# A vision-tower layer on one core: patch embedding in six steps, rank inputs with features in rows, and a new order of the streams

## What was changed

The patch embedding contracts 768 values. Before, 48 rows (channel by pixel row) with the lower and the upper eight pixel columns in two blocks made eight steps of 112 rows, one row of which carried the bias. After, all 128 rows hold pixels, six steps do it, and the bias is a bf16 matmul in three parts. Channel 2 is loaded a second time, shifted by eight columns, and three small VectorE copies replace one.

The rank inputs are computed with the 128 features in rows and tokens in columns; the weights of the experts are transposed, spread over the features by a matmul with a 0/1 matrix `sel`, and multiplied in that layout. The gate's logits are eight columns and are read from PSUM. The initial fills move from VectorE to GpSimd, and the lists of all engines are put in another order. The causal mask of pass 1 is as before.

```diff
 def load_x(n, b, c):          # c = 0..3 now, 4 DMAs for an image
...
-                pool.dma_start(xb[PATCH * c:PATCH * (c + 1), b, :, :], img[c]).then_inc(x_in[b].sem, 16)
+                skip = QH if c == CHANNELS else 0
+                pool.dma_start(xb[PATCH * c:PATCH * (c + 1), b, :, 0:IMG - skip],
+                               img[min(c, 2), :, :, skip:IMG]).then_inc(x_in[b].sem, 16)
 def patch(n, b, a, *held):
...
-                for q in range(QH):
-                    mm = pe.matmul(ps[0:HALF, 6 + b, a * D:(a + 1) * D],
-                                   xb[:, b, 7 * a:7 * a + 7, q:q + PATCH * (GRID - 1) + 1:PATCH],
-                                   w1_s[:, q, :], start=(q == 0), stop=(q == QH - 1))
+                dst = ps[0:HALF, 6 + b, a * D:(a + 1) * D]
+                pe.matmul(dst, ones_b[:, :], b1_s[:, :], start=True, stop=False)
+                for q in range(STEPS):
+                    mm = pe.matmul(dst, xb[:, b, 7 * a:7 * a + 7, q:q + PATCH * (GRID - 1) + 1:PATCH],
+                                   w1_s[:, q, :], start=False, stop=(q == STEPS - 1))
-            def gate(n, b, *held):
...
-                for a in range(2):
-                    cols = image_cols(b, a * TR, (a + 1) * TR)
-                    dst = ps[0:TR, 6 + b, 256 * a:256 * a + ER + EXPERTS]
-                    pe.matmul(dst, nT2[0:FC, 0, cols], wgl_s[0:FC, 0, :], start=True, stop=False)
-                    mm = pe.matmul(dst, nT2[0:FC + 1, 1, cols], wgl_s[0:FC + 1, 1, :], start=False, stop=True)
+            def gate(n, *held):
...
+                for t in range(4):
+                    cols = slice(t * TR, (t + 1) * TR)
+                    dst = ps[0:TR, 6, t * EXPERTS:(t + 1) * EXPERTS]
+                    pe.matmul(dst, nT2[0:FC, 0, cols], wgl_s[0:FC, 0, ER:], start=True, stop=False)
+                    mm = pe.matmul(dst, nT2[0:FC + 1, 1, cols], wgl_s[0:FC + 1, 1, ER:], start=False, stop=True)
+            def expert_in(n, *held):
...
+                pe.matmul(ps[0:ER, 7, 0:PT], wgl_s[0:FC, 0, 0:ER], nT2[0:FC, 0, :], start=True, stop=False)
+                pe.matmul(ps[0:ER, 7, 0:PT], wgl_s[0:FC + 1, 1, 0:ER], nT2[0:FC + 1, 1, :],
+                          start=False, stop=True).then_inc(hA_mm.sem, 1)
+            def spread_comb(n, *held):
+                pe.wait_ge(combT_copied.sem, combT_copied.at(n, 1))
...
+                pe.matmul(ps[0:ER, 5, 0:PT], sel_s[:, :], combT[:, :], start=True, stop=True).then_inc(sel_mm.sem, 1)
 def turn_hw(n, *held):
...
                 for t in range(4):
-                    pe.transpose(ps[0:ER, 4, t * TR:(t + 1) * TR], hw[:, t, :], id_s[0:TR, 0:TR])
-                    mm = pe.transpose(ps[0:1 + EXPERTS, 5, t * TR:(t + 1) * TR], comb[:, t, :], id_s[0:TR, 0:TR])
+                    mm = pe.transpose(ps[0:1 + EXPERTS, 4, t * TR:(t + 1) * TR], comb[:, t, :], id_s[0:TR, 0:TR])
 def qk2(n, m):                # v2 waits in the same way
...
-                    pe.wait_ge(hwT_copied.sem, hwT_copied.at(n, 2))
+                    pe.wait_ge(hw_done.sem, hw_done.at(n, 1))
+            def weigh(n):         # VectorE
+                dve.wait_ge(sel_mm.sem, sel_mm.at(n, 1))
+                dve.wait_ge(hA_copied.sem, hA_copied.at(n, 1))
+                dve.wait_ge(combT_copied.sem, combT_copied.at(n, 2))
...
+                dve.tensor_tensor(hwT[:, :], ps[0:ER, 5, 0:PT], hA[:, :], ALU.mult).then_inc(hw_done.sem, 1)
 TensorE's list for a loop turn, around the maxima of image 1 in pass 2 of the first attention:
...
                     pass2(0, i1, 0, 1, 1, ((max_done[0], i1, 12),))
-                    turn_max(0, i1, 1, ((av_copied[1], i_1, 6), (mT_copied[0], i1, 1),))
...
                     pass2(0, i1, 2, 0, 0, ((exp_done[0], i1, 3),))
```

More of the change, by code:

```diff
@@ L45 @@
 XR = CHANNELS * PATCH
-SHIFT = 64
+STEPS = 6
 EXPERTS, RANK = 8, 16
@@ L116, in vit_tower @@
         ps = ctx.enter_context(nc.psum_tensor("ps", [128, 8, 512], F32))
-        w1_s = sb("w1_s", [SHIFT + XR, QH, D])
+        w1_s = sb("w1_s", [128, STEPS, D])
+        b1_s = sb("b1_s", [65, D], BF16)
+        ones_b = sb("ones_b", [65, HALF], BF16)
+        b1_f = sb("b1_f", [1, D])
+        b1_t = sb("b1_t", [1, 3, D], BF16)
         w2_s = sb("w2_s", [FC + 2, 2, D])
@@ L182, in vit_tower @@
         weights_in = cnt("weights_in", 0)
-        bias_row = cnt("bias_row", 0)
+        b1_in = cnt("b1_in", 0)
+        b1_cut = cnt("b1_cut", 0)
+        ones_set = cnt("ones_set", 0)
         init_done = cnt("init_done", 0)
         wait_held = cnt("wait_held", 0)
-        x_in = [cnt(f"x_in{b}", CHANNELS * 16) for b in range(2)]
+        x_in = [cnt(f"x_in{b}", (CHANNELS + 1) * 16) for b in range(2)]
         x_copied = [cnt(f"x_copied{b}", 1) for b in range(2)]
@@ L226, in vit_tower @@
         n2T_copied = cnt("n2T_copied", 2)
-        gate_mm = cnt("gate_mm", 2)
-        gate_copied = cnt("gate_copied", 2)
+        gate_mm = cnt("gate_mm", 1)
+        hA_mm = cnt("hA_mm", 1)
+        hA_copied = cnt("hA_copied", 1)
+        combT_copied = cnt("combT_copied", 2)
+        sel_mm = cnt("sel_mm", 1)
         kept = cnt2("kept", 1)
@@ L459, in body @@
                 i3 = i + 3
+                if live(i0):
+                    cut_mid(1, i0, 2)
+                    cut_lo(1, i0, 2)
                 if live(i3):
@@ L480, in body @@
                     zero(i1, 2, 1)
+                    zero(i1, 3, 0)
+                    zero(i1, 3, 1)
                 if live(i2):
@@ L517, in body @@
                     cut_lo(1, i1, 1)
-                    cut_mid(1, i1, 2)
-                    cut_lo(1, i1, 2)
             for i in range(-3, LOOP_FROM):
                 body(i)
+                if i == -3:
+                    fills = [(gT[:, :, :], 0.0), (V[0][:, :, :, :], 0.0), (V[1][:, :, :, :], 0.0),
+                             (mx[:, :, :, :], 0.0), (comb[:, :, :], 1.0), (O[0][:, :, :], 1.0), (O[1][:, :, :], 1.0),
+                             (lg[:, :, :], 0.0), (Ks[0][SR:SR + PARTS, :, :], 1.0), (Ks[1][SR:SR + PARTS, :, :], 1.0),
+                             (nT2[:, :, :], 1.0), (P[:, :, :], 0.0),
+                             (V[0][:, :, :, HD:HD + 1], 1.0), (V[1][:, :, :, HD:HD + 1], 1.0),
+                             (packed[0][:, :, :], 1.0), (packed[1][:, :, :], 1.0)]
+                    assert len(fills) == N_INIT
+                    for k, (dst, value) in enumerate(fills):
+                        pool.memset(dst, value).then_inc(init_done.sem, 1)
+                        pool.wait_ge(init_done.sem, k + 1)
             with pool.Fori(LOOP_FROM, LOOP_TO) as i:
@@ L754, in body @@
                 i2 = i + 2
-                i3 = i + 3
+                if live(i1):
+                    pass1(0, i1, 10, 0, ((max_done[0], i1, 9),))
                 if live(i2):
+                    patch(i2, 0, 0, ((rest_done[1], i0, 3), (rest_done[0], i1, 3),))
                     patch(i2, 0, 1)
+                if live(i1):
+                    pass1(0, i1, 11, 1, ((max_done[0], i1, 10),))
                 if live(i_1):
-                    av(1, i_1, 5, ((mT_copied[0], i1, 1), (hwT_copied, i0, 2), (av_copied[1], i_1, 4),))
+                    av(1, i_1, 4, ((combT_copied, i0, 2), (av_copied[1], i_1, 3),))
@@ L766, in body @@
+                if live(i2):
                     turn_h0(i2, 0)
+                    patch(i2, 1, 1)
+                if live(i_1):
+                    av(1, i_1, 5, ((mT_copied[0], i1, 2), (hw_done, i0, 1), (av_copied[1], i_1, 4),))
                 if live(i1):
                     pass2(0, i1, 1, 0, 0, ((exp_done[0], i1, 1),))
-                if live(i2):
-                    patch(i2, 1, 1)
+                    pass2(0, i1, 1, 1, 1, ((exp_done[0], i1, 2),))
+                    av(0, i1, 0, ((av_copied[1], i_1, 5), (combT_copied, i0, 2),))
@@ new lines, in body @@
+                if live(i2):
+                    second(i2, 0, ((v_copied[1], i0, 1), (gelu_done, i2, 2),))
+                if live(i1):
+                    pass2(0, i1, 3, 1, 1, ((exp_done[0], i1, 6),))
+                    av(0, i1, 2, ((av_copied[0], i1, 1),))
+                    pass2(0, i1, 4, 0, 0, ((exp_done[0], i1, 7),))
+                    pass2(0, i1, 4, 1, 1, ((exp_done[0], i1, 8),))
+                    av(0, i1, 3, ((av_copied[0], i1, 2),))
+                    pass2(0, i1, 5, 0, 0, ((exp_done[0], i1, 9),))
@@ L821, in body @@
                 if live(i0):
-                    pass1(1, i0, 9, 1, ((max_done[1], i0, 8),))
-                    pass1(1, i0, 10, 0, ((max_done[1], i0, 9),))
+                    pass1(1, i0, 5, 1, ((max_done[1], i0, 4),))
+                    pass1(1, i0, 6, 0, ((max_done[1], i0, 5),))
                 if live(i2):
                     qk1(i2, 0, ((added[1], i_1, 1), (n1T_copied, i2, 1),))
+                    qk1(i2, 1, ((n1T_copied, i2, 2),))
                 if live(i0):
-                    pass2(1, i0, 0, 0, 1, ((max_done[1], i0, 10),))
-                    pass1(1, i0, 11, 0, ((max_done[1], i0, 11),))
```

(185 more changed lines are left out.)

248 lines of the change are left out of this document (98 added, 150 removed).

## The program it belongs to

```python
# x: (128, 3, 224, 224) f32;  D = 192, 12 heads of 16, 196 patches + 1 class token
h = patchify16(x) @ W1 + b1                      # 768 -> 192
h = gelu(layernorm(h) * ln_w + ln_b) @ W2 + b2
h = concat([cls_tok, h])                         # 197 tokens
h = h + causal_attention(layernorm(h))           # 12 heads, wq wk wv wo
n = layernorm(h)
probs   = softmax(n @ Wg.T + bg)                 # 8 experts
combine = top2(probs)                            # zero for the other six
hw      = (einsum('td,erd->ter', n, A) + ba) * combine[:, :, None]   # rank 16 -> 128 features
qkv     = n @ Wqkv.T + bqkv + 2 * (einsum('ter,eor->to', hw, Bm) + combine @ bb)
h = h + attention(qkv) @ Wproj.T + bproj         # not causal
```

## The kernel as it stood

| what | value |
|---|---|
| median of 3 runs | 4974.27 us (4966.73 to 4984.15) |
| the profiled execution | 4980.65 us, span 4979.0 us |
| TensorE matmul busy | 4620.7 us (93%) |
| TensorE weight load busy | 3756.8 us (75%) |
| VectorE, ScalarE, GpSimd busy | 62%, 48%, 38% |
| patch matmuls (L541) | 4096 records, which is 32 matmuls for a pair, two records each |
| mean granted TensorE clock | 0.977 of full speed |
| first matmul | at 33.69 us, after VectorE's copy of patch columns (L1268) |

### Its profile

The page is one execution under the profiler, slowest core; times in us unless marked ns, Lnnn a source line. Parts: engine busy times, 40 slices in busy tenths (PEclk is TensorE's granted clock), DMA queues, the critical chain, the costliest instruction groups (busy, mean ns, idle before and its releaser), DMA issues. The chain is left out here.

```text
span 4979.0 us, 127158 instructions
## 1 busy us (share of the span) xinstructions
PE 4620.7 (93%) x41344; PEld 3756.8 (75%) x41344; DVE 3096.4 (62%) x7253; ACT 2408.9 (48%) x4414; POOL 1868.4 (38%) x2948
## 2 busy tenths in 40 slices
PE   5899999999999999999999999999999999999996
PEld 4677777777777777777777777777777777777774
DVE  4556666666666666666656656656666666666653
ACT  1444544544544544554554555445445455455452
POOL 2333443443433433433433433433333434333331
PEclk8899999999999999999999999999999999999997
DMA  3344444444544544544544544554444444444431
GB/s 65 67 87 89 86 86 88 88 85 87 89 84 86 89 85 86 88 87 84 89 87 85 89 87 84 89 88 80 88 90 81 88 89 84 87 89 86 86 80 41
DMA packets 504371, 419.97 MB, mean 84 GB/s; under 512 B 115646, under 2 KB 485445, under 8 KB 504318
## 3 DMA queue, kind: packets, MB, share of 16 engines
q1 hardware_dynamic: 468798, 337.86, 32.7%
q0 software_dynamic: 24576, 77.09, 12.7%
q10 hardware_dynamic: 10944, 4.33, 0.5%
HBM read 118.61 MB, written 21.80 MB: 28 GB/s over the span
## 5 line engine op out<-in xcount | busy, mean ns | idle before, releaser
L1185 DVE TENSOR_REDUCE mx<-ps 98x4 f32<-98x788 f32 (+2 forms) x1536 | 1288.1, 870 | 579.9 <-PE ps L695 575.8
L990 ACT ACTIVATE P<-ps 99x788 f32<-99x788 f32 (+2 forms) x1536 | 1082.2, 742 | 218.9 <-PE ps L722 195.2
L541 PE MATMUL ps<-w_s,xb 112*98 112x192 f32 x4096 | 774.2, 343 | 34.1 <-DVE xb L1268 33.7
L722 PE MATMUL ps<-Qs,Ks 99*99 99x197 bf16 (+2 forms) x6144 | 665.8, 245 | 134.9 <-DMA Qs<-mT 97.7
L695 PE MATMUL ps<-Ks,Qs 96*98 96x197 bf16 (+2 forms) x6144 | 738.2, 243 | 54.1 <-DVE mx L1185 30.8
L722 PEld LDWEIGHTS ps<-Qs,Ks 99*99 99x99 bf16 (+1 forms) x6144 | 534.5, 127 | 329.5 <-issue 205.9
L413 POOL CAST parts<-rest 128x396 bf16<-128x396 f32 x384 | 197.7, 515 | 1544.4 <-DVE rest L1178 1544.4
L541 PEld LDWEIGHTS ps<-w_s,xb 112*98 112x98 f32 x4096 | 721.7, 258 | 59.5 <-issue 53.3
L695 PEld LDWEIGHTS ps<-Ks,Qs 96*99 96x99 bf16 (+1 forms) x6144 | 550.9, 126 | 132.6 <-DVE mx L1185 80.5
L743 PE MATMUL ps<-P,V 128*32 128x197 f32 x12288 | 614.9, 318 | 37.6 <-POOL P L450 33.9
L980 ACT ACTIVATE O<-ps 128x197 f32<-128x197 f32 x768 | 258.2, 336 | 636.1 <-PE ps L743 626.6
(11 more groups left out here) (99 smaller groups left out, 6539.7 us busy)
## 6 DMA issues: line engine op xcount, KB each, us to landing
Qs<-parts SPq DMA_DIRECT2D x768, 99.0 KB, 3.3
Ks<-parts SPq DMA_DIRECT2D x768, 99.0 KB, 3.5
xb<-in_x POOLq DMA_DIRECT2D x384, 196.0 KB, 7.3
Qs<-parts SPq DMA_DIRECT2D x768, 49.5 KB, 2.7
Ks<-parts SPq DMA_DIRECT2D x768, 49.5 KB, 2.3
packed<-O SPq DMA_DIRECT2D x512, 74.2 KB, 2.7
spread<-inv_dram SPq DMA_DIRECT2D x512, 74.2 KB, 2.3
out<-outb SPq DMA_DIRECT2D x256, 73.5 KB
```

The lines of the kernel that those rows point to most:

```text
L541: mm = pe.matmul(ps[0:HALF, 6 + b, a * D:(a + 1) * D], xb[:, b, 7 * a:7 * a + 7, q:q + PATCH * (GRID - 1) + 1:PATCH], w1_s[:, q, :], start ...
L722: mm = pe.matmul(ps[0:r, 2 * z + h // 2, c0 + lo:c0 + TOK], Ks[s][0:SR + PARTS, hd, tile_cols(2 * b + a)], Qs[s][0:SR + PARTS, hd, image_c ...
L990: nc.scalar.activation(dst, score_slot(z, ROWS[a], lo, TOK - lo), ACT.Exp, scale=SCALE).then_inc(exp_done[s].sem, 1)
L1185: dve.tensor_reduce(mx[0:ROWS[a], b, a, GH * g:GH * (g + 1)].rearrange("p (k h) -> p k h", k=2), score_slot(z, ROWS[a], 0, keys), AX_X, AL ...
```

## Timing with the edit

The edit hardly moved the run time (+0.38%).

The kernel after the change takes 4990.64 us (median of 20 runs, 4980.07 to 5005.55), the kernel before 4971.72 us (20 runs). The ratio is 1.0038, with a 95% interval of 1.0029 to 1.0047: slower by 0.4%, where 1.8% faster was forecast.

A forecast was written before the change was run, and what follows sets the result against it. The prediction took TensorE to bound the kernel: 106 us less work in 64 pairs and some 10 us from the opening, against 26 us of new waiting, sum about 90 us, giving 4885 us, between 4785 and 4985.

The forecast's parts named there:

- The copies of patch columns and the fourth load per image fall on engines with room: VectorE copies and the image load added by the change: claimed to fall on engines with room; no time was added.
- What is taken off TensorE comes off the time: Whole kernel: TensorE, busy 1470.28 of 1554 us, sets the time, so its savings count unless the new order makes waits.
- The strongest way to the other side: Maxima's DMA wait, one patch call less ahead: with the expert chain 2.2 us a pair, about 5005 us; slower 0.14.
- savings of 106 and 10 us: TensorE's work falls about 1.65 us a pair, 106 us in 64 pairs; the opening gives some 10 us.
- The patches, 2.55 us saved a turn: Patch embedding: six matmuls instead of eight in four tiles save 2.9 us a pair; bias matmuls return 0.35 us.
- The gate, 0.9 us added a turn: Gate 2.0 us a pair before; after, 1.2 us plus 2.0 us for three fp32 matmuls, less 0.3 us of transposes.
- New waiting of 0.4 us a turn for the longer expert chain: From chosen experts to q and k (transpose, copy, spread, multiply): 0.4 us of new waiting a pair, 26 us.
- The opening should give some 10 us: Kernel start, 33.69 us before the first matmul: the change should save some 10 us there.

## Looking back

### Why the prediction failed

The prediction was 4885 us, faster, and the kernel became slower: 4990.64 instead of 4971.72 us. **The main cause is the traffic of the fourth image load.** With that load cut to one of its 14 rows and nothing else changed in issues, copies or TensorE's work, the kernel took 4891.6 us. So 99 us is lost to some 23 MB of loads (101.88 MB against 78.87), more than the 80 us that the rest of the change gains (4971.72 less 4891.6). The six steps alone don't give these 80 us: in the kernel before, six of the eight patch steps without a further load gained nothing (4970.45 us).

*"The copies of patch columns and the fourth load per image fall on engines with room."* This is the step that failed: the prediction put the cost of the fourth load at nothing, and it is 99 us. The DMA engines are at 0.48 of their time in the steady stretch before the change, and this average hides where the load falls. The loads of the next pair start when a patch call frees their buffer, together with the last stacks of queries and keys, and in that part of a turn the DMA engines were full for some 16 us already (shares of 0.83, 1.02, 1.19 and 0.97 in four times 4 us). The DMA of the row maxima, 13.9 KB, is issued in the same microseconds, and TensorE can't go on with pass 2, the scores with these maxima subtracted, before it lands. With the full fourth load it held TensorE for 40.0 us in 1554 us, with the load cut for 4.5 us, in the same order of calls. A fourth load by itself, in the kernel before, cost 197 us. From the maxima's issue to the release of TensorE it is 9.19 us before and 9.18 us after (medians over the turns in which TensorE waited), 7.54 us with the load cut and 10.64 us with the fourth load alone in the kernel before: the other parts of the change bring the landing some 1.6 us nearer (by which of them is open), and the fourth load takes that back.

*What is taken off TensorE comes off the time.* It did not, where the work stands ahead of a wait for a DMA and the clock falls behind that wait. The kernel before with two of eight patch steps left out, 2.7 us less work in a turn by the traces, took 4970.45 us, which is no change; with the steps left out for the second image alone it was 45 us slower. Of the 2.7 us, 1.34 us came back as idle time and about 1.3 us as time at 1.2 GHz (3.60 instead of 0.99 us a turn). TensorE's share of 93% counted work that lay beside the landing of a DMA. The idle time that the prediction read, 4.2 us in a pair of 77.7 us, is a small misreading: the 1554 us hold 20.7 turns of 75.13 us, not twenty, and a turn has 3.9 us of gaps.

*The strongest way to the other side.* The prediction named this wait, with 5005 us as its price (4999 by its own terms: 2.2 us in 64 pairs against savings of 106 and 10 us), but gave the new order as the reason: one patch call less ahead of it. TensorE had almost as much to do between the maxima's issue and the wait as before, 7.29 against 7.46 us, since the second attention's v now stands there. The order stayed when the load was cut, and the wait was all but gone. So the place was right and the cause was not.

*The patches, 2.55 us saved a turn.* Right: by the distances of the records 11.49 us fell to 8.68 + 0.35 for the bias, 2.46 us less.

*The gate, 0.9 us added a turn.* Mis-sized: from 2.74 us (gate 2.04, transposes 0.70) to 4.14 us (gate 1.42, rank inputs 1.45, spread 0.93, transposes 0.34), 1.40 us more. The eight-column matmuls of the gate were put at 1.2 us, the rank inputs at 1.34 us, and the spread matmul, with 9 rows, at 0.67.

*New waiting of 0.4 us a turn for the longer expert chain.* Mis-sized: at the chain's end TensorE's weight loads waited 0.26 us a turn for VectorE's product (5.3 us in 20.7 turns), of which 0.06 us shows as a gap between matmuls. Idle time as a whole rose by 1.14 us, in other places: of it the maxima's DMA is 0.34 (40.0 against 32.9 us in 20.7 turns). More stands before pass 1, the first making of the scores, for VectorE's maxima (0.56 to 1.07 us a turn), before the transposes of the patches (0.13 to 0.48), and before the second attention's v (0 to 0.32); other waits shrank. The time at 1.2 GHz rose from 0.99 to 1.37 us. In sum, by these traces: 1.00 us less work, 1.14 us more idle time, 0.19 us more for the clock, 0.33 us more a turn. That is the balance against the kernel before, in whose order that wait stood too; against the same kernel with the fourth load cut, the load's price is 1.20 us of idle time and 0.38 us for the clock. That this kernel, with 4891.6 us, comes so near to the forecast of 4885 is partly luck: it has 1.04 us less work a turn instead of 1.65, but no new idle time instead of 0.4 us, and 0.37 us less at 1.2 GHz, which no term of the sum had, and nothing of the 10 us forecast for the opening.

*The opening should give some 10 us.* It gave nothing. The first patch matmul starts at 18.06 instead of 33.69 us, but the next step needs all weights. The timeline of TensorE, before and after, at the first transpose of a patch:

```profile
46.38 0.51 PE L557 MATMUL ps<-id_s,h0n 98*96 98x98 f32 x4 [1.44 <-DVE h0n L1170]
```

```profile
46.13 0.89 PE L579 MATMUL ps<-id_s,h0n 98*96 98x98 f32 x4 [17.12 <-DMA wo_s<-in_wo]
```

It waits 17.12 us for the weights' DMA, and the first pair's choice of experts comes 5.1 us later than before (163.25 against 158.12 us).

### What to carry to other kernels

Before a change that adds bytes, look at the DMA share of the few microseconds in which these bytes will move, not at that of the span: 0.48 on average was 1.0 where it counted. A wait of 1.6 us a turn for a small DMA says that the work ahead of it is padding: shortening that work (two of eight patch steps) lengthened the wait here and gained nothing, while a quicker landing (the fourth load cut) gained 99 us. Count what a wait costs with the clock that follows it.

### What the runs showed of the hardware

The stretches at 1.2 GHz in the steady turns of these eight traces lie at waits of TensorE, most of them at the wait for the maxima. In the kernel before with a fourth load, waits of 2.4 to 3.0 us came in all 55 turns with 6.8 us at half clock; in the kernel before, with waits of 1.6 to 1.9 us, 14 of 50 came with such a stretch, and the mean was 1.0 us. So 0.6 us more of idle time in a turn came with 3.4 us more of turn. The Trainium skill, "TensorE: Matmul & The Clock Gate", section "HAM oscillation — how this bites in real kernels", describes DMA waits after which the next matmuls start at half clock in each round. The trace agrees: 0.53 granted over the 6.65 us after a wait of 2.58 us. Why two kernels with about the same wait, 2.2 us in most turns with six steps and 2.4 us with six steps in the second image, spend 3.60 and 4.34 us of a turn at 1.2 GHz is not settled.

A DMA of 13.9 KB took 9.2 us from its issue to TensorE's release while the engines were full, and 7.5 us with the fourth load cut (medians over the turns in which TensorE waited). The records of its 36 packets show that it starts late: in the kernel after, at the three other places of a turn where it is issued, the last packet ends 1.8 to 2.0 us after the issue, and here the first starts at 6.2 us and the last ends at 7.2 us (medians); with the load cut it is 4.5 and 5.5 us, before the change 6.7 and 7.5 us.
